# A two-layer vision tower on one core: the weights of Q, K and V start 64 bytes further on in on-chip memory

## The chip, the cores and the metric

The kernel runs on one core of a Trainium2 chip. The metric is the device time of one execution in microseconds, lower is better. The five engines are PE (matrix multiplication, with its weight loads as PEld), ACT, DVE, POOL and SP, which here only starts transfers.

## The reference, cut to what matters

64 images are cut into 16 patches each, so there are 1,024 tokens of width 256. Then come two attention layers with 16 heads of 64, a feed-forward layer of width 1,024 between them and an int8 product at the end. What the change touches is the first step of each attention layer:

```python
q = jnp.einsum('bpm,hmd->bphd', x, Q_w) + Q_b
k = jnp.einsum('bpm,hmd->bphd', x, K_w) + K_b
v = jnp.einsum('bpm,hmd->bphd', x, V_w) + V_b
```

In the second layer the same three products are written `X @ W_qkv`.

## The kernel before, in words

**Tiles and stages.** The tokens are 8 tiles of 128, worked in two halves of 512. The kernel embeds the patches, then runs four attention passes: passes 0 and 1 are layer 0 on either half, passes 2 and 3 are layer 1. The feed-forward layer stands between passes 1 and 2 and the int8 product stands in and behind pass 3.

**Three products for one.** float32 numbers are split in a rounded part (HI) and the rest (LO), both of type fp32r, and each product is made as HI·HI + HI·LO + LO·HI. `split_product` (lines 594 to 605) issues these six multiplications for the two chunks k of the 256 features:

```python
for n, (k, a, b) in enumerate(terms):
    mm = pe.matmul(out, lhsT(a, k), rhs(b, k), ...)
```

The first operand is the stationary one: a weight load puts its 128 columns (512 bytes of each partition) into the array. The second is the moving one: its columns stream through. There are three callers:

- `project_qk` (line 607): the stationary operand is `wqkv[:, a, k, col:col + P]`, the moving one is `xt[:, b, k, :]`, 512 columns. It makes 64 outputs, so 384 multiplications.
- `project_v` (line 624): the stationary operand is `xt[:, a, k, i * P:(i + 1) * P]`, the moving one is `wqkv[:, b, k, col:col + HDIM // 2]`, 512 columns. It makes 32 outputs, 192 multiplications.
- `up` (line 738): the stationary operand is a part of `w1`, the moving one `xt`, 512 columns. It makes 16 outputs, 96 multiplications.

In the profile all of them are line 603. `banks<-xt,wqkv` is `project_qk`, `banks<-wqkv,xt` is `project_v` and `banks<-xt,w` is `up`.

**Other multiplications that the prediction reads.** `out_hi` (lines 702 to 720) and `out_lo` (lines 722 to 735) are the output projection with 256 moving columns. Lines 719 and 720 load the same stationary piece of `ot_hi` twice and stream `wo_hi` and then `wo_lo` against it; line 731 loads a piece of `ot_lo` and streams `wo_hi`. In passes 0 and 1, `wo_hi` is the tile `wo0_hi_a` for pairs 0 to 3 and `wo0_hi_b` for pairs 4 to 7. The patch embedding (lines 819, 820 and 822) streams 256 columns of the rounded embedding weights, which lie in `w1` except for one chunk, against patches that lie in `wqkv` for one step (24 multiplications of lines 819 and 820), in `w1` for the other, and in `patch_lo` for line 822. Line 757, the second feed-forward product, has 256 moving columns of type fp8.

**Where things lie.** `sb` (line 133) gives each buffer the next free multiple of 32 bytes, in the order in which the buffers are named. Each partition has the same layout. The starting bytes that matter, as this order and the sizes give them:

| buffer | starts at byte | remainder by 256 |
|---|---|---|
| `early` | 16,512 | 128 |
| `wqkv` | 51,328 | 128 |
| `wo0` (holds `wo_lo` of layer 0) | 100,480 | 128 |
| `w1` | 110,976 | 128 |
| `rhs` (holds `wo0_hi_b`) | 135,104 | 192 |
| `xt` | 151,488 | 192 |
| `ot` (holds `ot_hi`) | 184,256 | 192 |

`wo0_hi_a` lies in `early` at byte 45,184 and `ot_lo` of layer 0 at 28,800; both have the remainder 128. Every piece of `wqkv`, `xt`, `w1`, `ot` and `wo0` that an instruction reads starts a multiple of 512 bytes behind the start of its buffer, so all pieces of a buffer have the buffer's remainder by 256, and by 64 they all have the remainder 0.

**Order.** Each engine's order is written by hand; `uses_of_a` and `uses_of_d` fix the order in which the four banks of PSUM and the two double slots are used. PE's projections wait for a free bank, and in the first pass for the splits. ACT rounds the weights into `wqkv` (line 998, `split_hi`), DVE subtracts to get the rest (line 1423, `split_lo`). ACT empties each bank of a projection.

Of the kernel before, what the change touches and what calls it, by code (L numbers as in the profile page):

```python
# [32 lines left out]
P = 128  # L33
# [94 lines left out]
def build(nc, t):  # L128

    with ExitStack() as ctx:  # L130
        at = {}

        def sb(name, shape, dt=F32):
            at[name] = -(-nc.sbuf_base // 32) * 32
            return ctx.enter_context(nc.sbuf_tensor(name, shape, dt))
# [9 lines left out]
        patches = early[:, KF * (D + 2 * P):KF * (D + TOKENS)].rearrange("p (s k n) -> p s k n", k=KF, n=2 * P)  # L145
        tok_bias = sb("tok_bias", [P, D])
        pos = sb("pos", [P, D])
        wqkv = sb("wqkv", [P, 2, KD, 3 * HDIM], F32R)
        wo0 = sb("wo0", [P, PAIRS, D])
        bqkv = [sb(f"bqkv{l}", [P, 3 * PAIRS]) for l in range(2)]  # L150
        bq8 = [sb(f"bq8_{l}", [P, PAIRS]) for l in range(2)]
# [1622 lines left out]
```

## Time and profile before

| what | value |
|---|---|
| median of 3 runs | 291.49 us (291.34 to 291.66) |
| the profiled execution's own time | 291.72 us |
| its span, first to last instruction | 289.9 us |
| PE busy | 282.0 us, 97% |
| DVE, ACT, POOL busy | 221.0, 170.0, 98.6 us |
| mean granted clock of PE | 0.999 |

The profiled execution's own time is its span and 1.8 us around it, and stands 0.23 us above the median of the three runs. A multiplication's recorded duration runs from its start to a modelled end and overlaps with the next one, so what a multiplication costs PE is read from start to start: the start of the next row less the start of this one, divided by the number of instructions in the row.

### The profile page before, as it was taken

What the parts mean: (1) busy time and instruction counts of PE and PEld (TensorE: products, weight loads), DVE (VectorE), ACT (ScalarE), POOL (GpSimd) and SP (SyncE); (2) the same over time, 40 slices, a digit from 0 to 9 for tenths busy, and PEclk for the clock granted to TensorE, in tenths of its full rate; (3) what the DMA queues carried; (4) which work ended last, traced back from release to release, by engine and by line L of the source; (5) the groups of instructions that cost most, each with busy time, mean ns of one, the idle gap of its engine ahead of it and who ended that gap; (6) DMA issues with size and microseconds to landing.
All of it is one profiled execution on the core that took longest, in us unless ns stands there. A gap on an engine that the chain in (4) does not pass through costs nothing.

```text
span 289.9 us, 7941 instructions
## 1 busy us (share of the span) xinstructions
PE 282.0 (97%) x3406; PEld 240.2 (83%) x3406; DVE 221.0 (76%) x439; ACT 170.0 (59%) x303; POOL 98.6 (34%) x112
## 2 busy tenths in 40 slices
PE   8999999999999999999999999999999999999982
PEld 7898787888798788898888888788898987888981
DVE  0479989999669887970478597999980797988775
ACT  2387775864653367737386734657737564766741
POOL 4010250307334103437132220408433310195862
PEclk9999999999999999999999999999999999999999
DMA  6999300000000000310480000000000000000112
GB/s 216 398 406 417 112 2 2 3 2 2 0 5 0 2 1 2 111 39 2 135 337 1 0 2 1 2 2 0 5 2 2 0 0 2 2 3 2 40 38 72
DMA packets 6771, 17.22 MB, mean 59 GB/s; under 512 B 1360, under 2 KB 3024, under 8 KB 6224
## 3 DMA queue, kind: packets, MB, share of 16 engines
q1 hardware_dynamic: 6736, 16.71, 15.6%
q8 instruction: 27, 0.44, 0.6%
q14 instruction: 8, 0.07, 0.1%
HBM read 15.66 MB, written 1.05 MB: 58 GB/s over the span
## 4 chain that ended last, share of the span: by engine, by line
PE 85%; DVE 10%; ACT 2%; issue 1%; POOL 1%; DVEq 0%; ACTq 0%; POOLq 0%
PE banks L603 47%; PE banks L674 5%; PE dslot L719 5%; PE dslot L720 5%; PE dslot L731 5%; PE dslot L652 4%; PE dslot L798 4%; DVE kept L1548 3%; PE dslot L757 2%; DVE pt L1584 2%; PE banks L573 2%; PE banks L830 1%; PE dslot L819 1%; PE dslot L820 1%; PE dslot L822 1%
## 5 line engine op out<-in xcount | busy, mean ns | idle before, releaser
L603 PE MATMUL banks<-xt,wqkv 128*128 128x512 f32 x384 | 91.4, 394 | 0.0
L603 PEld LDWEIGHTS banks<-xt,wqkv 128*128 128x128 f32 x384 | 71.7, 188 | 16.1
L603 PE MATMUL banks<-wqkv,xt 128*128 128x512 f32 x192 | 50.4, 402 | 0.0
L1584 DVE STREAM_TRANSPOSE pt<-work 32x512 f32<-32x512 f32 x64 | 45.0, 703 | 1.2
L603 PEld LDWEIGHTS banks<-wqkv,xt 128*128 128x128 f32 x192 | 34.9, 188 | 8.1
L492 POOL TENSOR_TENSOR ot_lo<-early,ot_hi 128x512 fp32r<-128x512 f32 x16 | 20.8, 1321 | 59.6 <-ACT ot_hi L1034 59.6
L492 POOL TENSOR_TENSOR ot_lo<-ot_full,ot_hi 128x512 fp32r<-128x512 f32 x14 | 18.0, 1306 | 41.9 <-ACT ot_hi L1034 41.9
L1552 DVE TENSOR_TENSOR work<-dslot,alibi 32x512 f32<-32x512 f32 x32 | 22.0, 687 | 11.4 <-PE dslot L652 10.5
L720 PE MATMUL dslot<-wo_lo,ot_hi 128*128 128x256 f32 x128 | 30.5, 278 | 0.0
L1548 DVE COPY_PREDICATED kept<-keep,dslot 32x512 f32<-32x512 uint32 x32 | 23.7, 740 | 6.9 <-PE dslot L652 6.1
L410 POOL TENSOR_TENSOR rstd<-veps,mhalf 128x4 f32<-128x4 f32 x7 | 10.1, 1440 | 49.6 <-DVE veps L1319 49.6
L1017 ACT ACTIVATE work<-banks 128x512 f32<-128x512 f32 x24 | 14.3, 599 | 20.9 <-PE banks L603 19.1
L720 PEld LDWEIGHTS dslot<-wo_lo,ot_hi 128*128 128x128 f32 x128 | 24.1, 188 | 0.2
L603 PE MATMUL banks<-xt,w 128*128 128x512 f32 x96 | 23.0, 395 | 0.0
L603 PEld LDWEIGHTS banks<-xt,w 128*128 128x128 f32 x96 | 17.7, 188 | 3.8
L1034 ACT ACTIVATE ot_hi<-banks,bqkv 128x512 fp32r<-128x512 f32 x30 | 20.7, 690 | 0.0
L417 POOL TENSOR_TENSOR xt<-xt_full,xt 128x256 fp32r<-128x256 f32 x20 | 14.9, 779 | 10.4 <-ACT xt L979 10.4
L1056 ACT ACTIVATE work<-banks,b 128x512 fp8e4<-128x512 f32 x16 | 10.9, 688 | 11.1 <-PE banks L603 11.1
L674 PEld LDWEIGHTS banks<-pt,work 64*64 64x64 f32 x768 | 13.4, 134 | 4.7 <-issue 4.2
L1003 ACT ACTIVATE work<-banks,bq 128x512 f32<-128x512 f32 x16 | 11.0, 690 | 9.8 <-PE banks L603 9.8
L1008 ACT ACTIVATE early<-banks,bqkv 128x512 f32<-128x512 f32 x16 | 11.0, 688 | 9.8 <-PE banks L603 9.8
L499 POOL TENSOR_TENSOR h<-h,bo 128x256 f32<-128x256 f32 x16 | 13.7, 888 | 9.0 <-DVE xn L1330 9.0
(176 smaller groups left out, 528.5 us busy)
## 6 DMA issues: line engine op xcount, KB each, us to landing
work<-wqkv_dram SPq DMA_DIRECT2D x6, 512.0 KB, 10.4
early<-wqkv_dram SPq DMA_DIRECT2D x6, 512.0 KB, 5.1
ot<-w_dram SPq DMA_DIRECT2D x2, 1024.0 KB, 16.2
early<-first_dram SPq DMA_DIRECT2D x6, 256.0 KB, 4.8
early<-patches_dram SPq DMA_DIRECT2D x2, 768.0 KB, 7.5
wo<-wo_dram SPq DMA_DIRECT2D x1, 1024.0 KB, 16.3
early<-wo_dram SPq DMA_DIRECT2D x1, 1024.0 KB, 9.5
early<-patches_dram SPq DMA_DIRECT2D x3, 256.0 KB, 6.2
```

Source lines behind the costliest of these rows:

```text
L417: pool.tensor_tensor(xt[:, LO, :, cols], xt_full[:, :, cols], xt[:, HI, :, cols].bitcast(F32), ALU.subtract).then_inc(xt_lo, 1)
L492: pool.tensor_tensor(ot_lo[layer][:, pair, :], ot_full[layer][:, pair, :], ot_hi[:, pair, :].bitcast(F32), ALU.subtract).then_inc(o_lo, 1)
L603: mm = pe.matmul(out, lhsT(a, k), rhs(b, k), start=((k, a, b) == terms[0]), stop=((k, a, b) == terms[-1]))
L674: mm = pe.matmul(out[c][e * DH:(e + 1) * DH, at:at + HP], v[pair // 4 * HT + i][rows, head * DH:(head + 1) * DH], pt[rows, unit % 2, (e * ...
L719: pe.matmul(out, ot_hi[:, k, cols], wo_hi[layer][k], start=False, stop=False)
L720: pe.matmul(out, ot_hi[:, k, cols], wo_lo[layer][:, k, :], start=False, stop=False)
L731: mm = pe.matmul(out_of(p, i), ot_lo[layer][:, k, i * P:(i + 1) * P], wo_hi[layer][k], start=False, stop=(k == PAIRS - 1 and (i % 2 == 1 o ...
L1017: act.activation(v[n], filled((p, "v", n))[:, :], ACT.Copy).then_inc(act_emptied, 1)
L1034: ins = act.activation(dst[:, pair + j, :].rearrange("p (i c k) -> p i c k", c=2, k=HP), src, ACT.Identity, bias=bqkv[layer][:, 2 * PAIRS ...
L1548: ins = dve.copy_predicated(kept[rows, q % 2, :, :], m.broadcast_to([WIN, UNIT, WIN]), src)
L1552: ins = dve.tensor_tensor(dst.rearrange("p (h i) k -> p h i k", i=HT), src.rearrange("p (h i) k -> p h i k", i=HT), m, ALU.add)
L1584: last = dve.transpose(pt[rows, q % 2, :, near], S[rows, q % 2, :, :])
```

## The change

Ahead of `wqkv` a buffer of 64 bytes is allocated, behind it one of 448 bytes. Nothing reads or writes them.

```diff
         pos = sb("pos", [P, D])
+        sb("ahead_of_wqkv", [P, 16])
         wqkv = sb("wqkv", [P, 2, KD, 3 * HDIM], F32R)
+        sb("behind_wqkv", [P, 112])
         wo0 = sb("wo0", [P, PAIRS, D])
```

`wqkv` then starts at byte 51,392, with the remainder 192 by 256. All buffers behind it start 512 bytes further on, with the remainders that they had. `early`, `tok_bias` and `pos` stay where they were. No instruction, wait or transfer is added or removed.

## Rows read from the trace of the kernel before

**Rows 1.** The page: busy time of each engine, and the chain's shares.
```profile
PE 282.0 (97%) x3406; PEld 240.2 (83%) x3406; DVE 221.0 (76%) x439; ACT 170.0 (59%) x303; POOL 98.6 (34%) x112
...
PE 85%; DVE 10%; ACT 2%; issue 1%; POOL 1%; DVEq 0%; ACTq 0%; POOLq 0%
PE banks L603 47%; PE banks L674 5%; PE dslot L719 5%; PE dslot L720 5%; PE dslot L731 5%; PE dslot L652 4%; PE dslot L798 4%; DVE kept L1548 3%; PE dslot L757 2%; DVE pt L1584 2%; PE banks L573 2%; PE banks L830 1%; PE dslot L819 1%; PE dslot L820 1%; PE dslot L822 1%
```

**Rows 2.** The page: costliest groups, the multiplications of line 603.
```profile
L603 PE MATMUL banks<-xt,wqkv 128*128 128x512 f32 x384 | 91.4, 394 | 0.0
...
L603 PE MATMUL banks<-wqkv,xt 128*128 128x512 f32 x192 | 50.4, 402 | 0.0
...
L603 PE MATMUL banks<-xt,w 128*128 128x512 f32 x96 | 23.0, 395 | 0.0
```

**Rows 3.** Timeline of PE, 24 to 35 us.
```profile
start us, us, engine line op out<-in xcount [idle before <-releaser]
...
24.98 4.37 PE L603 MATMUL banks<-wqkv,xt 128*128 128x512 f32 x18
29.18 5.67 PE L603 MATMUL banks<-xt,wqkv 128*128 128x512 f32 x24
34.69 0.63 PE L603 MATMUL banks<-wqkv,xt 128*128 128x512 f32 x2
```

**Rows 4.** Timeline of PE, 86 to 98 us.
```profile
86.50 1.10 PE L731 MATMUL dslot<-wo_hi_b,ot_lo 128*128 128x256 f32 x8
87.44 2.97 PE L603 MATMUL banks<-wqkv,xt 128*128 128x512 f32 x12
90.25 5.76 PE L603 MATMUL banks<-xt,wqkv 128*128 128x512 f32 x24
95.85 1.56 PE L603 MATMUL banks<-wqkv,xt 128*128 128x512 f32 x6
```

**Rows 5.** Timeline of PE, 68.7 to 73 us.
```profile
70.33 0.28 PE L720 MATMUL dslot<-wo_lo,ot_hi 128*128 128x256 f32 x1
...
71.69 0.28 PE L720 MATMUL dslot<-wo_lo,ot_hi 128*128 128x256 f32 x1
71.80 1.12 PE L731 MATMUL dslot<-wo_hi_a,ot_lo 128*128 128x256 f32 x8
```

**Rows 6.** Timeline of PE, 82 to 83.6 us.
```profile
82.26 0.28 PE L719 MATMUL dslot<-wo_hi_b,ot_hi 128*128 128x256 f32 x1
...
83.43 0.28 PE L719 MATMUL dslot<-wo_hi_b,ot_hi 128*128 128x256 f32 x1
```

**Rows 7.** Windows of all engines; PEclk is PE's granted clock.
```profile
24.00:35.00 11.00, 11.00 (x54) 9.14 (x53) 10.73 (x26) 9.24 (x16) 0.25 (x1) 1.00 0.69 265
...
86.00:98.00 12.00, 12.00 (x100) 9.83 (x102) 10.41 (x30) 5.13 (x8) 4.31 (x5) 1.00 0.00 0
```

**Rows 8.** Line 731: durations, the least, the median and the most.
```profile
L731 PEld LDWEIGHTS dslot<-wo_hi_a,ot_lo x32: 187/192/192, 68.7 to 127.9; 128*128 128x128 f32 x32
...
L731 PEld LDWEIGHTS dslot<-wo_hi_b,ot_lo x32: 187/188/189, 83.5 to 140.2; 128*128 128x128 f32 x32
```

**Rows 9.** Chain in order of time: start, us, what.
```profile
25.14 11.11 PE banks L603 x48
...
148.73 3.49 PE dslot L757 x32
152.22 11.01 PE banks L603 x48
```

**Rows 10.** The same chain, first 30 us.
```profile
15.64 0.12 PE dslot L819
...
18.40 0.12 PE dslot L820
18.52 1.44 PE dslot L822 x12
```

**Rows 11.** Instructions that write the weights' buffer, with least, median and most.
```profile
L998 ACT ACTIVATE wqkv<-work x6: 1041/1090/1136, 17.0 to 27.1; 128x1024 fp32r<-128x1024 f32 x6
L1423 DVE TENSOR_TENSOR wqkv<-work,wqkv x6: 1216/1218/1220, 22.8 to 29.8; 128x1024 fp32r<-128x1024 f32 x6
```

## The prediction

> **What bounds the kernel now.** I read the page first. PE is busy for 97% of the span and makes 85% of the chain that ended last; line 603, the projections, is 47% of that chain alone [rows 1]. Its three groups have no idle time ahead of them [rows 2]: while projections run, PE waits for nobody. The granted clock is full in both windows that I looked at, also while DVE, ACT and POOL work beside it [rows 7], so the upper level, 2.4 GHz, holds, and 512 columns at one per cycle would be 213.3 ns (512 / 2.4).
>
> The change moves bytes and nothing else, so the question is whether a multiplication's pace hangs on where its operands lie. The page can't say: its means of 394 and 402 ns [rows 2] overlap with the next instruction. I went to PE's timeline and divided start to start by the count.
>
> - V, 18 in a row: (29.18 - 24.98) / 18 = **233.3 ns** [rows 3]. Another 12: (90.25 - 87.44) / 12 = 234.2 ns [rows 4].
> - Q and K, 24 in a row: (34.69 - 29.18) / 24 = **229.6 ns** [rows 3]. But one stretch, of the same shape and the same buffers, has (95.85 - 90.25) / 24 = 233.3 ns [rows 4]. Over the whole timeline I count those 24 at the second pace and the other 360 near the first.
> - The first feed-forward product, with `w1` for `wqkv`: 11.01 / 48 = 229.4 ns [rows 9].
>
> The instructions have one shape: 128 stationary columns, 512 moving ones, fp32r. Q, K and the feed-forward product have the moving operand at the remainder 192 by 256 and the stationary one at 128. V has it the other way round. I write such a pair as moving/stationary: 192/128 runs at 229.6, 128/192 at 233.3 ns. `w1` starts at another multiple of 128 than `wqkv` and gives the same pace, and within one stretch the pieces lie at many multiples of 512 bytes; so steps of 256 bytes and more seem to count for nothing, and the 512 bytes by which the other buffers move are costed at zero for a like reason.
>
> **The 256-column rows** have the other pairs, again in one shape:
>
> - 128/192 (`out_hi`, first pairs): (71.69 - 70.33) / 12 = 113.3 ns [rows 5].
> - 128/128 (`out_lo`, first pairs): (1.12 - 0.28) / 7 = 120 ns [rows 5], and the embedding has 0.12 us for each of 24 [rows 10].
> - 192/128 (`out_lo`, last pairs): (87.44 - 86.50) / 8 = 117.5 ns [rows 4].
> - `out_hi`, last pairs, alternates 192/192 with 128/192: (83.43 - 82.26) / 10 = 117 ns for each [rows 6]. If the 128/192 half still takes 113.3, the 192/192 half takes about 2 x 117 - 113.3 = 120.7.
>
> The weight loads agree: their median is 192 ns where the pair is 128/128 and 188 ns where it is 192/128 [rows 8]. An fp8 product of 256 columns, with a quarter of the bytes, needs 3.49 / 32 = 109 ns in every place [rows 9]. So four-byte operands pay for reading, and equal remainders pay most.
>
> The Trainium skill (TensorE: Matmul & The Clock Gate, Step-by-step: what each phase is for) says that TensorE reads the moving operand and the weights through two independent ports, and that loading the next tile's weights takes no read bandwidth from the running matmul. By that rule the two addresses couldn't matter and the sum of this change would be zero. The spread from 113.3 to 120 ns between equal shapes is against it here, unless something else than the places makes it.
>
> **The change part by part.** It removes and adds no instruction, no DMA and no wait, and no queue is passed.
>
> *Projections of Q, K and V.* `wqkv` gets the remainder 192, `xt` keeps it: all 576 become 192/192, and with equal shapes should take one pace, which I call T. No row has 192/192 at 512 columns. The bounds: below, twice the best 256-column pace, 2 x 113.3 = 226.7 ns; above, V's pace with the step from 128/192 to equal remainders added, 233.3 + 6.7 = 240.0 (it is also 2 x 120). From Q's and K's side the same step is 120 - 117.5 = 2.5 ns, which gives about 231.5 to 232. I take **T = 233.3**: it lies between the two carries, it is V's pace, and it is the one to which Q and K themselves already fall once [rows 4], the nearest row there is. Then Q and K cost 360 x (233.3 - 229.6) = 1.33 us more, and V nothing. All of it is on the path, since these groups have no idle time ahead. What could cover it is PE's waits further on, and PE is busy 97% of the span, so I subtract nothing.
>
> *Embedding.* The 24 multiplications of lines 819 and 820 whose patches lie in `wqkv` go from 128/128 to 128/192: 24 x (120 - 113.3) = 0.16 us less, on the chain [rows 10]. At worst the time goes into the wait for the split patches behind them: 0 to -0.16, and I take -0.16. Another 8, and 6 near the end, read `wqkv` as the moving operand; at 6.7 ns each they are under 0.1 us either way.
>
> *The up product and the output projections.* They keep their pairs: zero. The cover is none; if a move by 512 bytes did count, 96 of 512 columns at 3.7 ns would be 0.36 us, and I keep that inside the range.
>
> *Writing the weights.* ACT's 12 roundings take 1041 to 1136 ns in the same form already, and DVE's subtractions 1216 to 1220 [rows 11]. The start still lies on a multiple of 64 bytes. If each of the first six roundings took the whole spread of 0.1 us more, ACT, which has gaps in that window [rows 7], takes it without PE: zero, and at worst 0.1 us.
>
> Sum: 1.33 - 0.16 = **+1.2 us**. From the profiled execution's 291.72 that is 292.9; it stands 0.23 above the median of the runs, so the forecast from 291.49 is **292.7 us**, 0.4% slower. The bound between a change and none is 0.2%, about 0.6 us, which is what a measurement of this kernel can tell.
>
> **The rivals.**
>
> 1. *The equal pair is as dear as at 256 columns from V's side, T = 240.* Q and K pay 360 x 10.4 + 24 x 6.7 = 3.9, V 192 x 6.7 = 1.3, less 0.16: +5.0, **296.5 us**. For it: every equal pair in the trace is the slowest or next to it. Against: 128/192 is the best pair at 256 columns and the worst at 512, so the costs don't carry over in order. Chance 0.12.
> 2. *T falls to the first pace, 229.6.* V and the 24 stragglers gain 216 x 3.7 = 0.8, and with the embedding -1.0: **290.5 us**. This is the faster side: it happens in `project_v` alone, its price is 3.7 ns for each of 192, and it decides from T under 231 on. For it: then both have the moving operand at 192, and moving from 192 runs at 229.6 while moving from 128 runs at 233.3; perhaps the moving side alone counts at 512 columns. Chance 0.20.
> 3. *T reaches 226.7, the equal pair being the best at 512.* 360 x 2.9 + 216 x 6.6 = 2.5, with the embedding -2.6: **288.9 us**. For it: the order of pairs did turn over once between the lengths. Against: no 256-column row favours equal remainders. Chance 0.16.
> 4. *Next to nothing happens*: places don't count after all (291.5 us), or T lands near 231.5, where Q and K lose 360 x 1.9 = 0.7, V and the 24 gain 216 x 1.8 = 0.4, and the embedding 0.16: 291.6 us. Chance 0.16.
>
> That leaves 0.36 for the forecast, with T from 232.5 to 236; at 236 it is 360 x 6.4 + 216 x 2.7 ns less 0.16 us = 2.7 us, 294.2. Its own range is 291.9 to 294.2.
>
> **How the numbers follow.** Slower: 0.36 + 0.12 = 0.48. Same: 0.16. Faster: 0.20 + 0.16 = 0.36. Both signs hold much, so the range has to take in rivals 2 to 4: from 288.8 to 294.6 it leaves out rival 1 (0.12) and a little of the tails.
>
> **What would show it.** In the profile after, PE's timeline at the first projections: V and Q/K with the same pace start to start, and that pace is T. About 233 in the Q and K rows, with V unchanged, is the forecast; 229 or 226 in the V rows is rival 2 or 3; 240 in both is rival 1. The embedding's 24 should go from 120 to 113 ns, while the up product stays at 229.4 and `out_hi` and `out_lo` at their four paces. If V and Q/K still differ from each other, the remainders by 256 aren't what decides; if the up product moves, the 512 bytes count. If T changes but the time does not, PE's waits took it.

## The result, and the profile after

The changed kernel takes **289.66 us** (median, 289.50 to 290.41), the kernel before 291.41 beside it: a ratio of **0.9939**, 95% interval 0.9926 to 0.9952. A second comparison of the same two, among the experiments, gave 0.9950 (0.9935 to 0.9966). It is faster by 1.4 to 1.75 us, where the forecast was 1.2 us slower. Lines behind the edit carry numbers two higher: 605 is line 603 of before.

The page of the kernel after, its busy times, shares of the chain and the two groups that answer to [rows 1, 2]:

```profile
PE 279.6 (97%) x3406; PEld 239.5 (83%) x3406; DVE 221.8 (77%) x439; ACT 170.0 (59%) x303; POOL 97.1 (34%) x112
...
PE 85%; DVE 10%; ACT 2%; issue 1%; POOL 1%; DVEq 0%; ACTq 0%; POOLq 0%
...
L605 PE MATMUL banks<-xt,wqkv 128*128 128x512 f32 x384 | 90.5, 391 | 0.0
...
L605 PE MATMUL banks<-wqkv,xt 128*128 128x512 f32 x192 | 49.7, 398 | 0.0
```

The chain's shares by engine and the counts of instructions are the same. PE's busy time fell by 2.4 us, of which the two projection groups make 0.9 and 0.7; DVE's rose by 0.8, and POOL's, whose spans are rough, fell by 1.5. PE's timeline of the kernel after, from 87 to 97 us, answers to [rows 4] (start, duration of the row, count):

```profile
86.76 2.70 PE L605 MATMUL banks<-wqkv,xt 128*128 128x512 f32 x11
89.30 5.60 PE L605 MATMUL banks<-xt,wqkv 128*128 128x512 f32 x24
94.74 1.52 PE L605 MATMUL banks<-wqkv,xt 128*128 128x512 f32 x6
```

Start to start, Q and K take (94.74 - 89.30) / 24 = **226.7 ns**, where this stretch had 233.3. The V row ahead still has (89.30 - 86.76) / 11 = 230.9: behind other work it takes six to twenty multiplications of 224 to 241 ns until the pace is reached. Over the whole trace, leaving out steps of over 300 ns across a wait, the mean went from 229.7 to 227.5 ns for Q and K (375 steps) and from 233.4 to 229.4 for V (168 steps).

The chain of the kernel after in order of time answers to [rows 9]:

```profile
3.90 11.03 PE dslot L800 x48
...
24.36 10.98 PE banks L605 x48
...
150.85 11.01 PE banks L605 x48
```

The up product kept its 11.01 us for 48, so the 512 bytes by which its operands moved cost nothing. The first projections start at 24.36 in place of 25.14 us. Little of these 0.8 us belongs to the change: line 800, the embedding that waits for the first loads, took 11.03 us here and between 11.0 and 12.2 in the other profiles. A second profile of this same kernel had 11.96. I therefore compare a stretch that leaves it out: from the start of the first projections in the chain to the start of the last `tscale` (line 1373, here 1375) near the end. Its rows in the kernel after are the second row above and this one, from the chain at 262 to 292 us:

```profile
282.46 0.04 DVE tscale L1375
```

The same row in the kernel before:

```profile
284.69 0.04 DVE tscale L1373
```

The stretch is 258.1 us (282.46 - 24.36); before, it was 259.55 (284.69 - 25.14 [rows 9]). So **1.45 us** of the gain lie behind the start of the first projections; the steps of Q, K and V add up to 0.85 and 0.69 us less, 1.5 together.

### The profile page after: what moved, and what is told of

Same layout as the page of the kernel before. It is cut to its first block, busy times and chain, and to the rows that moved or that the text cites. A ratio compares the mean times of both kernels' runs of the same rounds, so it can differ in the third digit from the quotient of the medians.

```text
span 287.7 us, 7941 instructions
## 1 busy us (share of the span) xinstructions
PE 279.6 (97%) x3406; PEld 239.5 (83%) x3406; DVE 221.8 (77%) x439; ACT 170.0 (59%) x303; POOL 97.1 (34%) x112
## 4 chain that ended last, share of the span: by engine, by line
PE 85%; DVE 10%; ACT 2%; issue 1%; POOL 1%; DVEq 0%; ACTq 0%; POOLq 0%
PE banks L605 47%; PE banks L676 5%; PE dslot L721 5%; PE dslot L722 5%; PE dslot L733 5%; PE dslot L654 5%; PE dslot L800 4%; DVE kept L1550 3%; PE dslot L759 2%; DVE pt L1586 2%; PE banks L575 2%; PE banks L832 1%; PE dslot L824 1%; PE dslot L822 1%; PE dslot L821 1%
## 5 line engine op out<-in xcount | busy, mean ns | idle before, releaser
L605 PE MATMUL banks<-wqkv,xt 128*128 128x512 f32 x192 | 49.7, 398 | 0.0
L1023 ACT ACTIVATE work<-work 128x512 f32<-128x512 f32 x16 | 10.1, 630 | 12.9 <-DVE work L1565 12.8
```

What stands on the lines that cost most here:

```text
L605: mm = pe.matmul(out, lhsT(a, k), rhs(b, k), start=((k, a, b) == terms[0]), stop=((k, a, b) == terms[-1]))
```

## The experiments

**Table 1: every pair of places.** The core of the edit: one line like this for each of 16 pairs at 512 columns and 16 at 256.

```diff
+for n in range(36): mm = pe.matmul(banks[:, n // 6 % 4, 0:512],
+    still[:, 16 + n % 8 * 128:16 + n % 8 * 128 + 128],
+    moving[:, 32 + n % 4 * 512:32 + n % 4 * 512 + 512], start=(n % 6 == 0), stop=(n % 6 == 5))
```

> This kernel computes nothing of the reference: it fills two fp32r buffers with ones and issues 36 multiplications back to back for each pair of places, first of 512 and then of 256 moving columns, with the moving and the stationary buffer's reads at remainders 0, 64, 128 and 192 by 256 (16 pairs for each length). Theory A, equal remainders by 128 are best at 512 columns: the eight pairs with a difference of 0 or 128 run at 226.7 ns a multiplication, the eight others at 229 to 233. Theory B, equal remainders by 256: only the four pairs 0/0, 64/64, 128/128, 192/192 run at 226.7. Theory C, the place itself counts and not the difference: only 192/192, perhaps all with 192, run at 226.7. At 256 columns all three expect the paces of the kernel before: 113.3 ns for 128/192, 120 for 128/128 and 117.5 for 192/128.

PE's timeline of this kernel. Lines 60 to 63 have the moving operand at 0 and the stationary one at 0, 64, 128 and 192; lines 64 to 67 the moving one at 64, and so on; lines 76 to 91 are the same at 256 columns. The pace is the next start less this one, over 36:

```profile
13.30 8.32 PE L60 MATMUL banks<-moving,still 128*128 128x512 f32 x36
21.46 8.56 PE L61 MATMUL banks<-moving,still 128*128 128x512 f32 x36
29.86 8.53 PE L62 MATMUL banks<-moving,still 128*128 128x512 f32 x36
38.22 8.41 PE L63 MATMUL banks<-moving,still 128*128 128x512 f32 x36
...
104.45 8.56 PE L71 MATMUL banks<-moving,still 128*128 128x512 f32 x36
112.84 8.56 PE L72 MATMUL banks<-moving,still 128*128 128x512 f32 x36
...
129.61 8.41 PE L74 MATMUL banks<-moving,still 128*128 128x512 f32 x36
137.86 8.34 PE L75 MATMUL banks<-moving,still 128*128 128x512 f32 x36
146.04 4.47 PE L76 MATMUL banks<-moving,still 128*128 128x256 f32 x36
150.34 4.41 PE L77 MATMUL banks<-moving,still 128*128 128x256 f32 x36
```

(21.46 - 13.30) / 36 = 226.7 ns for 0/0, then 233.3 for 0/64 and 232.2 for 0/128. Lines 71, 74 and 75 are the kernel's own pairs: 233.1 for 128/192 (V before), 229.2 for 192/128 (Q and K before), 227.2 for 192/192 (both after). The settled pace, over the last 12 of each row, sorted by the difference, stationary less moving by 256:

| difference | 512 columns | 256 columns |
|---|---|---|
| 0 | 226.7 (4 pairs) | 119.6 to 120.0 |
| 64 | 233.3 (4 pairs) | 113.3 (2 pairs), 117.8 (2 pairs) |
| 128 | 231.7 to 232.6 | 118.8 to 119.0 |
| 192 | 228.8 to 228.9 | 117.8 (113.3 in tables 2 and 3) |

At 512 columns every pair in this table goes by its difference: theory B held, A and C fell. At 256 columns it isn't the difference alone, as the two paces for 64 show. Equal places are the *best* at 512 columns and the *worst* at 256, in one kernel and one shape of weight load.

**Nothing ahead of the weights, 512 bytes behind.**

```diff
-        wqkv = sb("wqkv", [P, 2, KD, 3 * HDIM], F32R)
+        wqkv = sb("wqkv", [P, 2, KD, 3 * HDIM], F32R); sb("behind_wqkv", [P, 128])
```

> 512 bytes are put behind the weights of Q, K and V, nothing ahead of them: all later buffers move as in the change, the weights do not. Theories A, B and C: no change, ratio 0.999 to 1.001, with Q and K at 229 ns and V at 233. Rival D, the gain comes from the 512 bytes by which the other buffers move: ratio 0.994.

Ratio 1.0001 (0.9991 to 1.0012); the stretch is 259.54 us. Rival D is out.

This kernel has every remainder of the kernel before, and yet one more stretch of Q and K runs at the dearer pace. PE's timeline of this kernel from 54 to 61 us:

```profile
54.52 5.75 PE L603 MATMUL banks<-xt,wqkv 128*128 128x512 f32 x24
60.10 1.10 PE L603 MATMUL banks<-wqkv,xt 128*128 128x512 f32 x4
```

The same in the kernel before:

```profile
54.72 5.67 PE L603 MATMUL banks<-xt,wqkv 128*128 128x512 f32 x24
60.22 1.10 PE L603 MATMUL banks<-wqkv,xt 128*128 128x512 f32 x4
```

That is (60.10 - 54.52) / 24 = 232.5 ns for (60.22 - 54.72) / 24 = 229.2. The stretch at 90 us is dear here too, 232.9 ns (rows not shown). So the pair 192/128 has two settled paces at 512 columns, near 229 and near 233. What chooses between them stays open.

**The weights 192 bytes further on.**

```diff
-        wqkv = sb("wqkv", [P, 2, KD, 3 * HDIM], F32R)
+        sb("ahead_of_wqkv", [P, 48]); wqkv = sb("wqkv", [P, 2, KD, 3 * HDIM], F32R); sb("behind_wqkv", [P, 80])
```

> The weights of Q, K and V move by 192 bytes, all later buffers by 512: the pairs moving/stationary by 256 become 192/64 for Q and K and 64/192 for V. Theory A (equal by 128): both at 226.7 ns, ratio 0.994 as in the change. Theory B (equal by 256): no gain, Q and K at 229 or more and V at about 233, ratio 0.998 to 1.003. Theory C (both at 192): no gain either.

Ratio **1.0034** (1.0022 to 1.0047), the stretch 260.43 us. PE's timeline of this kernel:

```profile
87.78 2.94 PE L603 MATMUL banks<-wqkv,xt 128*128 128x512 f32 x12
90.56 5.74 PE L603 MATMUL banks<-xt,wqkv 128*128 128x512 f32 x24
96.14 1.54 PE L603 MATMUL banks<-wqkv,xt 128*128 128x512 f32 x6
```

V 231.7 and Q and K 232.5 ns, table 1's pace for a difference of 128. With means of 232.8 for 229.7 over 375 steps that is 1.2 us more for Q and K, and 168 x 0.5 = 0.1 less for V: +1.1, for +0.9 in the stretch. So the same kind of edit can lose time as well.

**The weights stay, `xt` moves by 192 bytes.** This reaches equal places from the other side, at 128/128.

```diff
-        xt = sb("xt", [P, 2, KD, HALF], F32R)
+        sb("ahead_of_xt", [P, 48]); xt = sb("xt", [P, 2, KD, HALF], F32R); sb("behind_xt", [P, 80])
```

> The weights stay, and the transposed tokens xt move by 192 bytes (remainder 192 to 128), with 320 bytes behind them, so all later buffers move by 512: all 672 multiplications of line 603, the up product among them, become 128/128. Theories A and B (equal remainders): all three at 226.7 ns, 0.2 us more gain than the change from the up product and 0.1 to 0.2 less as the embedding stays: ratio 0.993 to 0.995. Theory C (192 as a place is what counts, not equality): V stays at 233 and Q and K do not gain, ratio 0.999 or more.

Ratio **0.9946** (0.9931 to 0.9961), the stretch 257.98 us. PE's timeline, and the up product in the chain of this kernel:

```profile
89.32 5.60 PE L603 MATMUL banks<-xt,wqkv 128*128 128x512 f32 x24
94.76 1.52 PE L603 MATMUL banks<-wqkv,xt 128*128 128x512 f32 x6
```

```profile
150.81 10.93 PE banks L603 x48
```

Q and K are at (94.76 - 89.32) / 24 = 226.7 ns again, and now the up product too is faster, 227.7 ns for 229.4. That `wqkv` itself moves isn't needed: the difference is what acts.

**The weights 32 bytes further on.** As the change, with 8 elements ahead and 120 behind.

> The weights of Q, K and V move by 32 bytes, all later buffers by 512: the pairs become 192/160 for Q and K and 160/192 for V, a difference of 32 either way. Theory B: equality must be exact or nearly so; the pace lies between that of 0 (226.7) and those of 64 and 192 (233.3 and 228.8), about 228 to 230 for both, ratio 0.995 to 0.999. If only whole steps of 64 bytes count (rounded down, 160 goes to 128): as before, 1.000.

Ratio 1.0028 (1.0015 to 1.0040), the stretch 260.61 us. PE's timeline:

```profile
90.64 5.76 PE L603 MATMUL banks<-xt,wqkv 128*128 128x512 f32 x24
96.24 1.56 PE L603 MATMUL banks<-wqkv,xt 128*128 128x512 f32 x6
```

A miss: I had expected something between the neighbours, and the pace is that of a difference of 64, (96.24 - 90.64) / 24 = 233.3 ns for Q and K, whose difference is 224 here.

**Table 2: small steps, other sizes.** The moving operand at 0, the stationary one d bytes further. Each case is a line like this, with its own numbers for d, for N moving and for w stationary columns.

```diff
+for n in range(36): mm = pe.matmul(banks[0:w, n // 6 % 4, 0:N],
+    still[:, d // 4 + n % 8 * 128:d // 4 + n % 8 * 128 + w],
+    moving[:, n % 4 * 512:n % 4 * 512 + N], start=(n % 6 == 0), stop=(n % 6 == 5))
```

> As the first table kernel, nothing of the reference is computed: 36 multiplications back to back for each case, now with the moving buffer's reads at remainder 0 by 256 and the stationary buffer's d bytes further. Theory B (the difference stationary less moving by 256 decides, because both streams are read at once): at 512 columns d = 256 and d = 512 give 226.7 ns like d = 0, d = 384 gives 232.5 like 128; steps of 16 to 48 bytes give paces between those of 0 and 64, so 226.7 to 233.4. bfloat16 operands of 512 columns show one pace at all four d, at most 217 ns, since half the bytes are read. With 64 or 32 stationary columns in place of 128 the weight load reads less, and the spread of 6.7 ns between d = 0 and d = 64 shrinks to at most half. Rival E (the pace hangs on the addresses alone, not on how much the weight load reads): the spread stays 6.7 ns at 64 and 32 stationary columns. At 256 columns 0/64 ran at 117.75 and 64/128 at 113.3 in the first table with the same difference: if the state that the multiplications ahead leave decides, 0/64 behind 64/128 now runs at 113.3; if the place decides, at 117.75.

PE's timeline of this kernel: lines 65 to 67 are d = 16, 32 and 48; 76 to 79 d = 240, 256, 384 and 512; 86 and 87 have 128 moving columns; 90 and 91 are bfloat16; 96 to 98 have 32 stationary columns, with d = 0, 64 and 128:

```profile
16.82 8.33 PE L65 MATMUL banks<-moving,still 128*128 128x512 f32 x36
24.99 8.55 PE L66 MATMUL banks<-moving,still 128*128 128x512 f32 x36
33.38 8.56 PE L67 MATMUL banks<-moving,still 128*128 128x512 f32 x36
...
108.82 8.34 PE L76 MATMUL banks<-moving,still 128*128 128x512 f32 x36
117.00 8.33 PE L77 MATMUL banks<-moving,still 128*128 128x512 f32 x36
125.17 8.53 PE L78 MATMUL banks<-moving,still 128*128 128x512 f32 x36
133.53 8.32 PE L79 MATMUL banks<-moving,still 128*128 128x512 f32 x36
...
174.88 4.18 PE L86 MATMUL banks<-moving,still 128*128 128x128 f32 x36
178.90 4.18 PE L87 MATMUL banks<-moving,still 128*128 128x128 f32 x36
...
198.48 7.93 PE L90 MATMUL banks<-moving_b,still_b 128*128 128x512 bf16 x35
206.25 7.93 PE L91 MATMUL banks<-moving_b,still_b 128*128 128x512 bf16 x36
...
247.21 8.50 PE L96 MATMUL banks<-moving,still 128*32 128x512 f32 x36
255.55 8.51 PE L97 MATMUL banks<-moving,still 128*32 128x512 f32 x36
263.90 8.45 PE L98 MATMUL banks<-moving,still 128*32 128x512 f32 x36
```

- d = 16 gives 226.9 ns and d = 240 gives 227.2, like 0; d = 32 has 233.1. 256 and 512 are like 0, 384 like 128. So the period is 256 bytes, and a difference of 16 either way is as good as none (8 is not, see table 3). Between the multiples of 64 the pace isn't smooth: settled, from rows not shown, it is 234.6 for d = 96, 230.0 for 176 and 233.3 for 224.
- 384 columns, from rows not shown, settle at 173.3, 176.7, 175.8 and 173.3 ns for d = 0, 64, 128 and 192: there equal places are among the cheapest, as at 512.
- bfloat16 runs at (206.25 - 198.48) / 36 = 215.8 ns (36 were issued, the trace lacks the record of one); all four d settle there. With half the bytes the place counts for nothing in this shape.
- 128 moving columns take (178.90 - 174.88) / 36 = **111.7 ns** at every d, more than twice what their columns need at one per cycle of 2.4 GHz (53.3). The weight load sets that pace, as table 3 shows with shorter loads, and 256 columns (106.7 ns) are still shorter than it.
- The spread between d = 0 and 64 shrinks from 6.7 to 2.5 ns (settled, 230.0 and 232.5, from rows not shown) with 64 stationary columns, and with 32 it is gone: 231.7 and 231.9 (d = 128 settles at 230.6 there). So it is the two streams together that matter, and rival E is out. But the cheap case gets *dearer*, by 5.0 ns, and the dear one cheaper by only 1.6. If the weight load only stood in the stream's way, a smaller load couldn't cost more.
- The same 256-column case, 0/64, ran at 117.8 in table 1 and at 113.3 here, and 64/128 at 113.3 there and at 117.8 here (rows not shown).

**Table 3: history.**

> A third table kernel, again nothing of the reference. (1) At 512 columns, offsets of 8 bytes either way give 226.7 ns like 0 and 16 did; 20 and 24 bytes and 232 lie at 226.7 or 233.3, which shows where the step is. (2) If the weight load of 128 fp32r columns alone sets the pace of short multiplications (111.7 ns at 128 moving columns, whatever the places), 64 moving columns show 111.7 too, and 128 moving columns with 64 or 32 stationary ones show less. (3) If the paces at 256 moving columns differ because load and stream are nearly as long there, then with 64 or 32 stationary columns the spread between d = 0 and d = 64 goes away or turns. (4) The same case, 256 columns with d = 64, stands behind 0, 128 and 192 at 256 columns and behind 64 and 0 at 512: if the history decides between 113.3 and 117.75, it shows both values within this one kernel; if not, one. Theory B asks for nothing else than that the d = 0 case at 512 columns shows 226.7 behind every predecessor.

PE's timeline of this kernel, set up as table 2's: lines 72 and 73 are 512 moving and 96 stationary columns with d = 0 and 64; lines 74 and 75 have 64 moving columns with d = 0 and 64; line 77 is 128 moving and 32 stationary columns; lines 82 to 85 are 256 columns with d = 0, 64, 128 and 64:

```profile
74.99 8.44 PE L72 MATMUL banks<-moving,still 128*96 128x512 f32 x36
83.27 8.39 PE L73 MATMUL banks<-moving,still 128*96 128x512 f32 x36
91.50 4.10 PE L74 MATMUL banks<-moving,still 128*128 128x64 f32 x36
95.43 7.65 PE L75 MATMUL banks<-moving,still 128*128 128x64 f32 x36
...
106.41 2.33 PE L77 MATMUL banks<-moving,still 128*32 128x128 f32 x36
108.58 4.27 PE L78 MATMUL banks<-moving,still 128*64 128x256 f32 x36
...
129.24 4.41 PE L83 MATMUL banks<-moving,still 128*128 128x256 f32 x36
133.48 4.44 PE L84 MATMUL banks<-moving,still 128*128 128x256 f32 x36
137.75 4.24 PE L85 MATMUL banks<-moving,still 128*128 128x256 f32 x36
141.84 4.24 PE L86 MATMUL banks<-moving,still 128*128 128x256 f32 x36
```

- Lines 83 and 85 are letter for letter the same case: (133.48 - 129.24) / 36 = 117.8 behind d = 0, (141.84 - 137.75) / 36 = 113.6 behind d = 128. The history decides, and the pace then stays. It isn't simply the difference just ahead: in table 1 both 0/64 (117.8) and 64/128 (113.3) stood behind a difference of 0.
- At 512 columns d = 0 settles at 226.7 behind every predecessor in the tables, d = 64 at 233.3 and d = 192 at 228.9.
- With 32 stationary columns, 128 moving ones take (108.58 - 106.41) / 36 = 60.3 ns in place of 111.7: the load was the bound there.
- At 512 columns with 96 stationary ones the order turns over: (83.27 - 74.99) / 36 = 230.0 ns for d = 0 and (91.50 - 83.27) / 36 = 228.6 for d = 64. So equal places are best with a full load of 128 columns and not with 96. At 256 columns with 64 or 32 stationary ones, d = 0 and 64 both settle at 113.3.
- Offsets of 8, 20 and 24 bytes at 512 columns settle at 230.4, 233.3 and 231.1, and 232 bytes at 231.2 (rows not shown). 8 bytes miss my expectation of 226.7, and 24 and 232 bytes lie at neither of the two paces that I had named, so the fine structure stays open.
- Line 74 has (95.43 - 91.50) / 36 = 109.2 ns, and 111.7 once settled, as expected, but line 75 says nothing of places: from 96 to 103 us the granted clock was 0.50, the lower level, behind a stretch of such short multiplications. From line 77 on it was full again.

**The change again, and `w1` moved too.** The change with `w1` 64 bytes further ran twice, the second time beside the change itself.

```diff
-        w1 = sb("w1", [P, 2, KD, FFN], F32R)
+        sb("ahead_of_w1", [P, 16]); w1 = sb("w1", [P, 2, KD, FFN], F32R); sb("behind_w1", [P, 112])
```

> On top of the change, the feed-forward weights w1 move by 64 bytes with 448 behind them, so that the up product becomes 192/192 and the output projection's rest in layer 1 (ot_lo lies over w1) becomes 128/192. Theory B with the 256-column table: 96 up multiplications from 229.2 to about 227 ns, 0.2 us less; 64 multiplications of line 731 from 120 to 113.3, 0.4 us less; the embedding about 0.1 us more. Sum 0.5 us below the change: ratio 0.991 to 0.993 to the kernel before. Theory C or no further effect: 0.994.

> The change itself once more, beside the next kernel on one chip. All theories: ratio 0.994. From the first projection to the last kernel stretch before the scales the profile should be 258.0 us, 1.4 us less than before; what the profile gains or loses beyond that lies ahead of the first projection, in the landing of the first loads.

> The kernel with w1 moved by 64 bytes too, once more. If its paces gain 0.4 us that stay, ratio 0.9925, 0.0015 below the change beside it; if the lower granted clock at the end takes them back, as the last int8 product's 1.0 for 0.6 us in its first profile suggests, ratio 0.994 as the change, with that product again at 1.0 us.

With `w1`: 0.9940 (0.9927 to 0.9954) and 0.9941 (0.9922 to 0.9960); the change beside the second: 0.9950. The paces came near what table 1 said: the chain has 10.94 us for the 48 of the up product, and most of line 731 in layer 1 runs at 113.3 to 113.9 in place of 119.2 to 120.1 ns. The stretch is 257.68 and 257.78 us, 0.3 to 0.4 less than the change's 258.10 and 258.04, where I had expected 0.5 less. Both ratios lie above the 0.991 to 0.993 that I had expected, and in the whole time this kernel can't be told from the change, with intervals of plus or minus 0.4 us and more. In the first profile the gain went at the end, where the last int8 product ran under the lower granted clock (0.50); its chain at 262 to 292 us:

```profile
283.13 0.04 DVE tscale L1373
283.78 1.02 PE banks L784 x4
```

It took 1.02 us, and 0.61 in the kernels before and after. In the second profile it took 0.61, and in that of the weights 32 bytes further on 1.00, so it is no fixed loss of this layout.

## Why the prediction was wrong

The forecast was 1.2 us slower and the kernel became faster. The stated range, 288.8 to 294.6 us, holds the measured time only because it had been drawn over rivals of both signs; the working behind the forecast doesn't explain it.

- **What bounds the kernel:** held. The projections have no cover, so their paces reach the end one for one: Q and K gain 0.85 us in 375 steps, V 0.69 in 168, together 1.5, for 1.45 in the stretch. No wait took it back.
- **One pace T for Q, K and V:** held, at the settled pace. That steps of 256 and 512 bytes are free: held (ratio 1.0001, and table 2's d = 256 and 512). That the remainders by 256 settle the pace: held for the mean, but one pair of remainders can have two paces, as below.
- **T = 233.3: this step failed.** T is 226.7, the lower of my two bounds. I had carried the order of the pairs from 256 columns to 512: equal places dearest, and "nearest row" for the rest. The tables show that the order doesn't carry: equal places settle at 120 ns at 256 columns, where they are the dearest, and at 226.7 at 512, where they are the cheapest. Why it turns over is argued, not shown: at 256 columns PE is close to another limit, the weight load with its 111.7 ns, and at 512 the stream is twice as long. For it speaks that at 256 columns with 64 or 32 stationary ones the spread between d = 0 and 64 is gone (113.3 both). The sign that the order doesn't carry stood in my text, as what speaks against rival 1: 128/192 is best at 256 and worst at 512. I drew from it a chance of 0.16 for rival 3, but not that no sign can be had from the 256-column rows at all. The other ground, that Q and K "already fall" to 233.3 once, was no evidence for 192/192 either.
- **The stretch at 233.3:** it is a second settled pace of the pair 192/128 itself, seen once in the kernel before and twice with 512 bytes behind the weights (232.5 and 232.9 ns). The tables never show it at 512 columns (228.8 to 228.9 for a difference of 192). Table 3 shows that a pace can be kept from the multiplications ahead, at 256 columns; that the same happens here is not shown.
- **The embedding:** right in direction. Its 24 went from about 119.8 to 118.3 ns, not to 113.3: 0.04 us for 0.16. A few of the 24 read `wqkv` on both sides and became 192/192. The pair 128/192 has two settled paces at 256 columns, 113.3 and 117.8, and I had taken the lower.
- **Rival 3** gave 288.9 us, 2.6 less, and rival 2 gave 290.5; the measured 289.66 and 290.02 lie between them, and the settled 226.7 ns decides for rival 3. Its mechanism was right and its terms too large: V gains 4.0 ns in the mean and not 6.6, and Q and K 2.3 for 2.9, since behind other work six to twenty multiplications at 224 to 241 ns come before 226.7 returns.
- **The rule** of the Trainium skill (TensorE: Matmul & The Clock Gate, Step-by-step: what each phase is for), that the weight load takes no read bandwidth from the running matmul, I had read as "the two addresses can't matter". So read it doesn't hold for fp32r here: 226.7 against 233.3 ns for nothing but a shift by 64 bytes. That read bandwidth is what is lost isn't shown; the smaller loads that cost more speak against it as the whole reason. For bfloat16, 215.8 ns at all four places agrees with the rule.

## What to carry to other kernels

Where TensorE is the bound and both operands are fp32r, the places of the operands are worth up to 3% of a multiplication: for 512 moving and 128 stationary columns put both at the same remainder by 256 bytes. Don't carry the order of such paces over to another length or another width of the weight load; a table of back-to-back multiplications for the shape in question costs one short kernel. It gives the settled paces: the kernel itself also has the multiplications behind each wait, and for the pair 192/128 a second pace that the table never showed. Read paces start to start, since the mean duration of a row (394 and 391 ns here) hides them in its overlap.

## What the runs showed of the hardware that was not expected

- Equal places with a full weight load (226.7 ns) are faster than the same stream with a load of three quarters (230.0 ns) or a quarter of the columns (231.7 ns). Which part of the chip makes this so stays open; no run here separates the candidates.
- An fp32r weight load of 128 columns holds a multiplication to 111.7 ns at 128 moving columns; with 32 columns loaded it is 60.3 ns.
- The same instructions settle at 113.3 or 117.8 ns (256 columns, 64 bytes apart), by what ran ahead of them. At 512 columns, 192 bytes apart, a stretch of 24 took 229.2 ns each in one kernel and 232.5 in another with the same remainders.
- The first loads held the embedding for 11.03 us in one profile of the changed kernel and for 11.96 in the other: more than half of what the change brings, from one execution to the next.
